# Two groups of unused products in TensorE's waits, in a graph network kernel on one Trainium2 core

## The chip, the core and the metric

The kernel runs on one core of a Trainium2 chip. The metric is the device time of one execution in microseconds. The engines are TensorE (PE in the profile; PEld is its weight load), VectorE (DVE), ScalarE (ACT), GpSimd (POOL) and SyncE (SP), which here only issues DMAs. TensorE's clock has two levels, 1.2 and 2.4 GHz; the profile gives the granted clock as a share of the full one.

## What is computed

Two layers on a graph of 256 nodes with 512 features each and 4352 edges (sorted by destination, self loops among them). The first is a normalised adjacency applied to `relu(layernorm(x)) @ W`. The second gathers node channels for each edge, multiplies them with the output of a small filter net on the edge's attributes and with the edge's vector, and adds the results up at a node.

```
h = relu(layernorm(x));  adj = min(count(src, dst) symmetric, 1) + I, scaled by 1/sqrt(deg) on both sides
x = x + adj @ (h @ W0) + bias0
h = relu(layernorm(x))
hs = h[:, :128] @ w_in_s;  hv = (h[:, 128:] as [128, 3]) @ w_in_v        # node channels
f  = ssp(edge_attr_20 @ W1 + b1) @ W2 + b2, times edge_weight            # filter net
edge products of hs[dst], hv[dst] with edge_attr_4 and f, of which 8 of 16 columns are used
agg = segment_sum(edge products, src)
x = x + [ssp(agg_s @ w_f2o1_s) @ w_f2o2_s, agg_v @ w_f2o1_v @ w_f2o2_v]
```

## The kernel before

Each engine has a program of its own, written out by hand, with semaphores between them. There is no loop over cores and no planner: the order in each engine's program is the order of execution. Edges lie on the partitions, in T = 34 tiles of 128; four tiles make a group, so there are NG = 9 groups. Gathers and scatters are matrix products with one-hot tiles that VectorE makes.

TensorE's program, in order:

- Eight products of `warmup`, a tile of zeros (L494), as soon as VectorE has set it (L363). They go into bank 0, which nobody reads.
- `adjacency` (L500): for each edge tile two products of one-hot tiles, added up in banks 4 and 5. Tiles 0 and 1 first. Then a wait for the DMAs of `f_sb` and `w1_sb`, the filter net's input and first weights, and then tiles 2 to 5.
- `hidden` (L511): the filter net's first layer, three products of up to 512 columns.
- Transposes of the first normed features (L520), tiles 6 to 11 of the adjacency, the first layer's product (L528) with the rest of the adjacency (12 to 33) in its midst.
- VectorE turns the finished adjacency into `CI` (L393); TensorE transposes it (L564); VectorE takes the maximum and the degree (L398). GpSimd raises that to the power -1/2 (L321), ScalarE and VectorE split the scaled product into two parts (L247, L416), and TensorE applies the adjacency (L572).
- One product of output weights (L578), and `filters(0)` and `filters(1)`: each is one product for b2 (L549, 512 columns, bf16) and four for W2 (L552, 256 columns each).
- `transposes` (L588) of the second normed features. Those of half 0 wait for `neg_h2`, which ScalarE makes at L253 from VectorE's residual sum (L426), and for the copy of the output weights.
- `node_channels(0)` (L595, 32 columns each), `filters(2)`, `node_channels(1)`, `filters(3)`, `filters(4)`.
- A loop over groups: `gather(g)` (L618, 16 records for a group), `filters(g + 4)`, `scatter(g - 2)` (L634). `gather(0)` waits until ScalarE has scaled both halves of H (L270), whose scale is made by GpSimd (L332, L334) from ScalarE's sums of squares (L260). Gathers go into banks 0, 1 and 7, so the first use of bank 0 after the first layer's product is `gather(0)`.
- The output products.

VectorE multiplies each gathered group with its filter (L451 to L458) and weights a filter group three ahead (L176 to L178); GpSimd does that for groups 0 and 1. A two-pass f32 product shows as two records.

Of the kernel before, what the change touches and what calls it, by code (L numbers as in the profile page):

```python
# [5 lines left out]
def gnn_preln_kernel(nc, x, idx, dst_row, f_t, yr, w0, bias0, w1, w2, b2, w_in, w_o1s, w_o1vt, w_o2s, w_o2v,  # L6
# [8 lines left out]
    P = 128  # L15
# [16 lines left out]
    WARM = 8  # L32
# [18 lines left out]
    def tiles(g):  # L51
        return min(TG, T - TG * g)

    ctx = ExitStack()
    with ctx:
        def sb(name, shape, dt=fp32):
            return ctx.enter_context(nc.sbuf_tensor(name, shape, dt))
# [63 lines left out]
        warmup = sb("warmup", [P, 512], bf16)  # L121
# [12 lines left out]
        bank = [ctx.enter_context(nc.psum_tensor(f"bank{i}", [P, 512], fp32)) for i in range(8)]  # L134
# [15 lines left out]
        def wave(t):  # L150

            return next(i for i, (t0, t1) in enumerate(WAVES) if t0 <= t < t1) + 1
# [5 lines left out]
        def weighted(g):  # L158

            return (q["WY0"], g + 1) if g < EARLY else (q["WY"], g - EARLY + 1)  # L160
# [22 lines left out]
        @block.sync  # L183
        def _(sp):
            sp.dma_start(idx_sb[:], idx).then_inc(d_idx, 16)
            sp.dma_start(x_sb[:, :, :], x.rearrange("(a p) d -> p a d", p=P)).then_inc(d_x, 16)
            sp.dma_start(w0_sb[:, :, :], w0.rearrange("(k p) n -> p k n", p=P)).then_inc(d_w0, 16)
            sp.dma_start(eye_sb[:, :, :], eye).then_inc(d_eye, 16)
            sp.dma_start(b0_sb[:], bias0.broadcast_to((P, D))).then_inc(d_b0, 16)
            sp.dma_start(win_sb[:], w_in).then_inc(d_win, 16)  # L190
            sp.dma_start(o1s_sb[:], w_o1s).then_inc(d_o1s, 16)
            sp.dma_start(dst_bc[:], dst_row.broadcast_to((P, E))).then_inc(d_dst, 16)
            sp.dma_start(o1vt_sb[:], w_o1vt).then_inc(d_o1v, 16)
            sp.dma_start(o2s_sb[:], w_o2s).then_inc(d_o2s, 16)
            sp.dma_start(o2v_sb[:], w_o2v).then_inc(d_o2v, 16)

            for a in range(NH):
                sp.wait_ge(q["ov"], a + 1)
                sp.dma_start(out[a * P:(a + 1) * P, B:], o_sb[:, a, B:]).then_inc(d_out, 16)
            sp.wait_ge(d_out, 16 * (NH + 1))  # L200
# [288 lines left out]
        @block.tensor  # L489
        def _(pe):  # L490

            pe.wait_ge(q["warmup"], 1)
            for _ in range(WARM):
                nc.tensor.matmul(bank[0][:, :], warmup[:, 0:P], warmup[:], start=True, stop=True)  # L494

            def adjacency(ts):
                for t in ts:
                    pe.wait_ge(q["onehot"], wave(t))
                    for a in range(NH):
                        last = nc.tensor.matmul(bank[4 + a][:, 0:N], Os[:, t, a * P:(a + 1) * P], Od[:, t, :],  # L500
                                                start=(t == 0), stop=(t == T - 1))
                if t == T - 1:
                    last.then_inc(q["adj"], 1)

            adjacency(range(0, 2))
            pe.wait_ge(d_f, 16)
            pe.wait_ge(d_w1, 16)

# [23 lines left out]
            def filters(g):  # L532
                n = tiles(g)
                if g == 0:
                    pe.wait_ge(q["hXlo"], 1)
                    pe.wait_ge(q["hYlo"], 1)
                    pe.wait_ge(q["w2lo"], 1)
                    pe.wait_ge(q["b2p"], 3)
                    pe.wait_ge(q["ones"], 1)
                if g == 1:  # L540
                    pe.wait_ge(q["A"], NH)
                if g == 2:
                    pe.wait_ge(q["h2T0"], 1)
                if 3 <= g < 3 + EARLY:
                    pe.wait_ge(q["Wsb"], g - 2)
                elif g >= 3 + EARLY:
                    pe.wait_ge(*weighted(g - 3))
                ps = fbank[g][:, 0:n * P]
                nc.tensor.matmul(ps, ones[:], b2p[:].unsqueeze(1).broadcast_to((96, n, P)), start=True, stop=False)  # L549
                for i, stack in enumerate((hX, hY)[0:n // 2]):  # L550
                    for part in (w2_hi, w2_lo):
                        last = nc.tensor.matmul(ps[:, 2 * P * i:2 * P * (i + 1)], stack[:, g * P:(g + 1) * P], part[:],  # L552
                                                start=False, stop=(2 * i + 2 == n and part is w2_lo))
                last.then_inc(q["W"], 1)
# [13 lines left out]
            for p, (part, ready) in enumerate(((hW_hi, "hW_hi"), (hW_lo, "hW_lo"))):  # L568
                for b in range(NH):
                    pe.wait_ge(q[ready], b + 1)  # L570
                    for a in range(NH):
                        last = nc.tensor.matmul(bank[4 + a][:, :], A[:, b, a * P:(a + 1) * P], part[:, b, :],  # L572
                                                start=(b == 0 and p == 0), stop=(b == NH - 1 and p == 1))
# [4 lines left out]
            nc.tensor.matmul(bank[6][:, 0:B], o1vt_sb[:], o2v_sb[:], start=True, stop=True).then_inc(q["wc"], 1)  # L578
            filters(0)
            filters(1)  # L580

            def transposes(a):
                pe.wait_ge(q[("neg_h2", "h2")[a]], 1)
                if a == 0:
                    pe.wait_ge(q["wcs"], 1)
                for k in range(4):
                    src = h2[:, a, 0:B] if k == 0 else h2[:, a, B:].rearrange("p (b c) -> p c b", c=3)[:, k - 1, :]
                    last = nc.tensor.transpose(bank[6 + a][:, k * P:(k + 1) * P], src, id_sb)  # L588
                last.then_inc(q["tp2"], 1)
# [66 lines left out]
            for a in range(NH):  # L656
                n = slice(a * P, (a + 1) * P)
# [3 lines left out]
                                 stop=True).then_inc(q["fin"], 1)  # L661
            pe.wait_ge(q["os1T"], 1)
            for a in range(NH):
                n = slice(a * P, (a + 1) * P)
# [71 lines left out]
```

## Time and profile before

| | us |
|---|---|
| median of 2 timed runs | 87.95 |
| the two runs | 86.7, 89.2 |
| the profiled execution, its own time | 86.2 |
| its span, from the first to the last instruction | 84.1 |
| mean granted TensorE clock in it | 0.913 |
| TensorE busy | 72.4 (86%) |
| VectorE busy | 61.5 (73%) |
| ScalarE busy | 35.1 (42%) |
| GpSimd busy | 41.1 (49%) |

The time is 2.1 us longer than the span. A record's duration includes the engine's latency, so neighbouring matmul records overlap: the spacing of their starts tells what one costs in a row. The granted clock is read for a stretch, as a mean; 1.00 is 2.4 GHz and 0.50 is 1.2 GHz.

### The profile page before, as it was taken

How to read it: one execution, taken by the hardware profiler on the slowest of the kernel's cores; microseconds unless marked ns; L12 is line 12 of the kernel's file. 1: busy time of each engine (PE TensorE's matmuls, PEld its weight loads, DVE VectorE, ACT ScalarE, POOL GpSimd, SP SyncE). 2: the span in 40 equal slices, each digit the busy share in tenths (PEclk: the TensorE clock that was granted, in tenths of full speed). 3: DMA queues.
4: the chain of work that ended last, by engine and by line, in shares of the span. 5: the costliest groups of instructions: out<-in, count | busy, mean ns of one | idle time of the engine just before them, and what ended most of it. 6: DMA issues, size and time to landing. Idle time of an engine off the chain costs nothing.

```text
span 84.1 us, 1304 instructions
## 1 busy us (share of the span) xinstructions
PE 72.4 (86%) x477; PEld 60.7 (72%) x477; DVE 61.5 (73%) x135; ACT 35.1 (42%) x55; POOL 41.1 (49%) x39
## 2 busy tenths in 40 slices
PE   4940999999998970599999999999999999999830
PEld 1310749488452660499899999999999999999620
DVE  1736999993379999698100999999999684791480
ACT  0230029915504920961600235274855747550610
POOL 2000009995029990079960386697777867600000
PEclk9999579999999999855556999999999999999997
DMA  1899999920000000000000000000000000000024
GB/s 27 208 263 371 359 431 397 392 82 8 0 0 0 0 0 0 0 0 0 0 0 0 12 0 0 0 0 0 0 8 0 4 0 0 0 0 0 8 93 156
DMA packets 3482, 5.93 MB, mean 70 GB/s; under 512 B 588, under 2 KB 2368, under 8 KB 3348
## 3 DMA queue, kind: packets, MB, share of 16 engines
q1 hardware_dynamic: 2320, 4.89, 16.7%
q10 hardware_dynamic: 1156, 0.96, 3.8%
q8 instruction: 4, 0.07, 0.3%
q14 instruction: 2, 0.02, 0.1%
HBM read 5.32 MB, written 0.52 MB: 69 GB/s over the span
## 4 chain that ended last, share of the span: by engine, by line
PE 69%; DVE 13%; DMA 8%; ACT 3%; issue 3%; ACTq 1%
PE bank L618 20%; PE bank L634 19%; PE bank L500 9%; DMA w_sb<-w 8%; PE bank L552 5%; PE bank L528 4%; PE bank L595 4%; DVE OdT L407 4%; PE bank L511 3%; PE bank L549 2%; DVE hW_lo L416 2%; DVE hY L413 2%; DVE hX L412 2%; PE bank L520 1%; ACT h L253 1%
## 5 line engine op out<-in xcount | busy, mean ns | idle before, releaser
L618 PE MATMUL bank<-H,OdT 128*128 128x128 f32 x136 | 17.8, 289 | 0.0
L618 PEld LDWEIGHTS bank<-H,OdT 128*128 128x128 f32 x136 | 17.3, 206 | 0.0
L634 PE MATMUL bank<-OsR,Mh 128*128 128x256 f32 x68 | 16.8, 287 | 0.0
L634 PE MATMUL bank<-OsR,Ml 128*128 128x256 f32 x68 | 16.5, 284 | 0.0
L344 POOL TENSOR_TENSOR Ml<-dst_bc,Mh 128x512 fp32r<-128x512 f32 x8 | 10.3, 1283 | 9.1 <-ACT Mh L280 9.1
L634 PEld LDWEIGHTS bank<-OsR,Ml 128*128 128x128 f32 x68 | 12.9, 190 | 0.0
L634 PEld LDWEIGHTS bank<-OsR,Mh 128*128 128x128 f32 x68 | 12.8, 188 | 0.0
L500 PE MATMUL bank<-OdT,Os 128*128 128x256 bf16 x68 | 8.9, 289 | 3.2 <-DMA w_sb<-w 3.2
L304 POOL TENSOR_SCALAR o1s_sb<-o1s_sb 32x128 f32<-32x128 f32 x1 | 5.8, 5756 | 11.8 <-DMA o1s_sb<-w_o1s 11.8
L500 PEld LDWEIGHTS bank<-OdT,Os 128*128 128x128 bf16 x68 | 7.0, 104 | 5.6 <-issue 4.3
L451 DVE TENSOR_TENSOR dst_bc<-bank,WY 128x256 f32<-128x256 f32 (+1 forms) x9 | 3.6, 400 | 8.6 <-PE bank L618 8.6
L348 POOL TENSOR_TENSOR Ml<-dst_bc,Mh 128x512 fp32r<-128x512 f32 x7 | 9.0, 1289 | 1.5 <-ACT Mh L282 1.5
L280 ACT ACTIVATE Mh<-dst_bc 128x512 fp32r<-128x512 f32 (+1 forms) x9 | 5.5, 607 | 10.0 <-DVE dst_bc L452 10.0
L242 ACT ACTIVATE OsR<-Os 128x1024 fp32r<-128x1024 bf16 (+1 forms) x9 | 8.9, 1000 | 0.0
L282 ACT ACTIVATE Mh<-dst_bc 128x512 fp32r<-128x512 f32 (+1 forms) x9 | 5.5, 607 | 7.4 <-DVE dst_bc L458 7.4
L528 PE MATMUL bank<-w_sb,h1T 128*128 128x512 f32 x16 | 7.4, 596 | 0.0
L407 DVE TENSOR_SCALAR OdT<-dst_bc,id_iota 128x2176 f32<-128x2176 int32 x4 | 6.7, 1727 | 0.0
L359 DVE TENSOR_TENSOR Os<-iota_r,idp 128x512 bf16<-128x512 bf16 (+3 forms) x7 | 5.6, 800 | 0.1
L359 DVE TENSOR_TENSOR OdT<-iota_r,idp 128x512 bf16<-128x512 bf16 (+3 forms) x7 | 5.6, 799 | 0.0
L321 POOL TENSOR_TENSOR scales<-deg,neghalf 128x2 f32<-128x2 f32 x2 | 3.2, 1612 | 4.4 <-issue 4.4
L552 PE MATMUL bank<-w_hi,hX 128*128 128x256 f32 x9 | 5.0, 561 | 0.0
L458 DVE TENSOR_REDUCE dst_bc<-dst_bc 128x128 f32<-128x384 f32 (+1 forms) x9 | 5.0, 557 | 0.0
(109 smaller groups left out, 129.7 us busy)
## 6 DMA issues: line engine op xcount, KB each, us to landing
dst_bc<-dst_row SPq DMA_DIRECT2D x1, 2176.0 KB, 13.0
w_sb<-w SPq DMA_DIRECT2D x1, 1024.0 KB, 9.0
x_sb<-x SPq DMA_DIRECT2D x1, 512.0 KB, 5.8
out<-x_sb SPq DMA_DIRECT2D x2, 192.0 KB, 1.9
f_sb<-f_t ACTq DMA_DIRECT2D x1, 378.0 KB
b_sb<-bias SPq DMA_DIRECT2D x1, 256.0 KB, 9.5
eye_sb<-eye SPq DMA_DIRECT2D x1, 128.0 KB, 9.1
w_sb<-w ACTq DMA_DIRECT2D x1, 128.0 KB, 8.0
```

What stands on the lines that cost most here:

```text
L242: nc.scalar.activation(OsR[:, g % RG, 0:n, :], Os[:, t0:t0 + n, :], ACT.Copy).then_inc(q["OsR"], 1)
L280: nc.scalar.activation(Mh[:, o, 1, 0:n, :], M[:, o, 1, 0:n, :], ACT.Copy).then_inc(q["MhB"], 1)
L304: nc.gpsimd.tensor_scalar(o1s_sb[F:2 * F, :], o1s_sb[F:2 * F, :], IS3, 0.0, ALU.mult, ALU.add).then_inc(q["o1"], 1)
L344: nc.gpsimd.tensor_tensor(Ml[:, o, 1, 0:n, :], M[:, o, 1, 0:n, :], Mh[:, o, 1, 0:n, :].bitcast(fp32), ALU.subtract).then_inc(q["MlB"], 1)
L348: nc.gpsimd.tensor_tensor(Ml[:, o, 0, 0:n, :], M[:, o, 0, 0:n, :], Mh[:, o, 0, 0:n, :].bitcast(fp32), ALU.subtract).then_inc(q["MlA"], 1)
L359: last = nc.vector.tensor_tensor(into[:, t0:t1, :].rearrange("p t (h k) -> p t h k", k=2), nodes, of_edge, ALU.is_equal)
L407: nc.vector.tensor_scalar(OdT[:, a, lo:hi], dst_bc[:, lo:hi], iota_c[:, a:a + 1], None, ALU.is_equal).then_inc(q["OdT"], 1)
L500: last = nc.tensor.matmul(bank[4 + a][:, 0:N], Os[:, t, a * P:(a + 1) * P], Od[:, t, :], start=(t == 0), stop=(t == T - 1))
L528: last = nc.tensor.matmul(bank[a][:, :], h1T[:, a, k, :], w0_sb[:, k, :], start=(k == 0), stop=(k == KD - 1))
L552: last = nc.tensor.matmul(ps[:, 2 * P * i:2 * P * (i + 1)], stack[:, g * P:(g + 1) * P], part[:], start=False, stop=(2 * i + 2 == n and pa ...
L618: last = nc.tensor.matmul(gbank[g % RG][:, j * C:(j + 1) * C], OdT[:, a, t * P:(t + 1) * P], H[:, a, :], start=(a == 0), stop=(a == NH - 1))
L634: last = nc.tensor.matmul(bank[4 + b][:, 0:N], part[:, g % RG, b, j, :], OsR[:, g % RG, j, :], start=(t == 0 and part is Mh), stop=(t == T ...
```

## The change

The loop of the warm-up becomes a helper, `keep_busy(n)`, which issues n of the same products: 128 partitions, 512 columns, bf16, zeros, into bank 0. It is called with 8 as before; with 14 after the adjacency's tiles 0 and 1, ahead of the waits for `f_sb` and `w1_sb`; and with 12 after `filters(1)`, ahead of the second transposes. No wait and no other instruction is changed.

```diff
+            def keep_busy(n):
+                for _ in range(n):
+                    nc.tensor.matmul(bank[0][:, :], warmup[:, 0:P], warmup[:], start=True, stop=True)
+
             pe.wait_ge(q["warmup"], 1)
-            for _ in range(WARM):
-                nc.tensor.matmul(bank[0][:, :], warmup[:, 0:P], warmup[:], start=True, stop=True)
+            keep_busy(WARM)
...
             adjacency(range(0, 2))
+            keep_busy(14)
             pe.wait_ge(d_f, 16)
             pe.wait_ge(d_w1, 16)
...
             filters(0)
             filters(1)
+            keep_busy(12)
```

## Rows read from the trace of the kernel before

**Rows 1.** The page's clock line, 40 slices of 2.1 us, in tenths.
```profile
PEclk9999579999999999855556999999999999999997
```
**Rows 2.** The chain of waits in order of time: start us, us, what.
```profile
1.90 6.40 DMA w_sb<-w
...
8.38 1.86 PE bank L500 x8
10.25 2.60 PE bank L511 x6
...
35.69 1.89 PE bank L595 x8
37.57 0.43 PE bank L549
38.00 0.85 PE bank L552 x4
38.85 1.55 PE bank L595 x8
...
42.99 4.87 PE bank L618 x32
47.85 0.22 PE bank L549
48.07 0.48 PE bank L552 x4
48.56 1.78 PE bank L618 x16
```
**Rows 3.** TensorE's instructions in order of time: start us, us, line, tiles, count, idle before.
```profile
1.18 3.58 PE L494 MATMUL bank<-warmup 128*128 128x512 bf16 x8 [1.18 <-DVE warmup L363]
4.57 0.63 PE L500 MATMUL bank<-OdT,Os 128*128 128x256 bf16 x4
8.38 1.86 PE L500 MATMUL bank<-OdT,Os 128*128 128x256 bf16 x8 [3.19 <-DMA w_sb<-w]
...
34.24 1.12 PE L588 MATMUL bank<-id_iota,h 128*128 128x128 f32 x8 [3.13 <-ACT h L253]
```
**Rows 4.** Busy time by stretch: from:to, its length, engines (instructions), PEclk, DMA share, GB/s.
```profile
5.20:8.00 2.80, 0.00 (x0) 0.00 (x0) 0.90 (x3) 0.00 (x0) 0.00 (x0) 1.00 1.01 321
...
8.38:11.40 3.02, 3.02 (x10) 1.87 (x11) 2.95 (x7) 0.00 (x0) 0.00 (x0) 0.50 1.10 360
...
31.10:34.20 3.10, 0.02 (x1) 0.00 (x0) 3.06 (x7) 0.72 (x1) 0.52 (x1) 1.00 0.00 0
34.20:35.30 1.10, 1.05 (x8) 0.93 (x8) 0.43 (x1) 1.08 (x3) 0.00 (x0) 1.00 0.00 0
...
35.69:42.99 7.30, 7.30 (x32) 6.94 (x33) 4.28 (x6) 3.12 (x7) 6.67 (x8) 0.50 0.00 0
42.99:45.50 2.51, 2.51 (x13) 2.51 (x13) 0.00 (x0) 0.00 (x0) 0.51 (x1) 0.50 0.00 0
```
**Rows 5.** ScalarE and VectorE in order of time, around 20 to 25 us.
```profile
20.98 1.16 ACT L234 ACTIVATE hY<-za 64x1152 fp32r<-64x1152 f32 x1
...
21.59 0.76 DVE L393 SCALAR_TENSOR_TENSOR CI<-bank,eye_sb 128x256 bf16<-128x256 f32 x2 [1.83 <-PE bank L500]
...
24.54 1.35 DVE L412 TENSOR_TENSOR hX<-za,hX 64x1152 fp32r<-64x1152 f32 x1
```
**Rows 6.** GpSimd and ScalarE in order of time, 37 to 44 us.
```profile
37.48 1.69 POOL L334 TENSOR_TENSOR s<-ve,neghalf 128x2 f32<-128x2 f32 x1
39.20 0.37 ACT L270 ACTIVATE H<-bank,s 128x128 f32<-128x128 f32 x1 [2.08 <-POOL s L334]
...
42.68 0.83 POOL L178 TENSOR_TENSOR WY<-w_sb,y 128x384 f32<-128x384 f32 x1
```
**Rows 7.** VectorE in order of time: the first product of groups 0 and 1.
```profile
46.16 0.42 DVE L451 TENSOR_TENSOR dst_bc<-bank,WY 128x256 f32<-128x256 f32 x1 [5.92 <-PE bank L618]
...
49.59 0.41 DVE L451 TENSOR_TENSOR dst_bc<-bank,WY 128x256 f32<-128x256 f32 x1
```

## Prediction

> **What bounds the kernel now.** I read the page first, then the chain of waits, then TensorE's order of time, then the granted clock by stretch. The page's clock line [rows 1] has two dips to 5 tenths, slices 5 and 6 and slices 17 to 22. The chain [rows 2] shows what stands on the path there. In the first dip it goes from the landing of the filter net's weights straight onto TensorE (8 adjacency products, 6 hidden-layer records); in the second it is TensorE without a break: node channels, filters, node channels, filters, then 32 gather records. From 47.85 us to the end of the scatters the chain is nearly all TensorE, so a microsecond gained ahead of it should reach the end.
>
> Ahead of each dip TensorE stands idle [rows 3]: 3.19 us until the DMA lands, and 3.13 us until ScalarE's negated second norm (L253). The clock by stretch [rows 4] puts this together. It still reads 1.00 through 5.20:8.00 with no matmul at all, and is 0.50 (1.2 GHz) from 8.38 to 11.40, under busy work. It reads 1.00 through 31.10:34.20, nearly idle, and 1.00 in the transposes; then it is 0.50 from 35.69 to 42.99 and on to 45.50, though TensorE is busy all of this time. It falls behind a pause, and then stays low for several microseconds of work. The change fills both pauses with products whose result nobody reads.
>
> **What one filler costs.** It is a bf16 product of 512 columns. The trace has that size at both levels: the b2 product of a filter group (L549) takes 0.43 us in the low stretch and 0.22 us at 47.85 in the high one [rows 2]. The warm-up's own eight take 3.58 us, that is 0.45 each with the tail, the low price [rows 3]. They are products of zeros, too, and the four adjacency products behind them take 0.63 us, less a tail of 0.27, so 0.12 each, against 0.23 each (8 in 1.86) after the first pause [rows 2, 3]. So the clock had risen by 4.6 us, on zeros. That a filler of zeros counts is thus shown here.
>
> **First filler, 14 products.** TensorE is through with the two early adjacency tiles at about 5.0 us (4.57 plus four at 0.12). At 0.22 us each the 14 take 3.1 us, to 8.1; the DMA lands at 8.30 (1.90 + 6.40 [rows 2]). Cost nothing, with 0.2 us of slack: the cover is the DMA wait. At the low price they would take 6.0 us, to 11.0, 2.6 us past the 8.38 at which TensorE now goes on. I take the high price, as the clock is up at 4.6 in this execution. The gain: 3.02 us of the work behind the landing ran at 0.50, which at full clock is 1.5 us. The parts agree: 8 adjacency products go from 1.86 to 8 x 0.12 = 0.96 or a little less, the hidden layer loses the remaining 0.6. Zero is the other bound, if the clock falls anyway.
>
> Does the gain of 1.5 us get through? Next on the path VectorE takes the finished adjacency at 21.59, and it had been idle for 1.83 us by then, waiting for TensorE [rows 5]; 1.5 fits in. ScalarE's high half of hX and hY ends at 22.14 (20.98 + 1.16), and VectorE's subtraction that needs it starts at 24.54 now, 23.0 then [rows 5]: it fits too, by 0.9 us. From there to L253 the chain is VectorE on its own results, which simply start earlier. So **-1.5 us**.
>
> **Second filler, 12 products.** The second filter group's records end at 31.1; its issue ends a little earlier. 12 x 0.22 = 2.6 us, to 33.7 at most; the transposes wait until 34.24 [rows 3]. Cost nothing, 0.5 us of slack (both sides move by 1.5 together). At 0.43 they would take 5.2 us and end 2.1 us late.
> If the clock then stays up, in the old frame of time: the node channels of half 0 start at 35.69 as before. Eight of their records take 1.89 and 1.55 us low [rows 2]. No row has them at full clock. The bounds are half of 1.55, 0.78, and no change at all, 1.55. I take the price of the gather records, 1.78 / 16 = 0.11, so 0.9 for eight, because they too load 128 f32 columns of weights for each record. A filter group is 0.22 + 0.48 = 0.70 instead of 0.43 + 0.85 = 1.28 [rows 2]. The sum of TensorE: 35.69 + 0.9 + 0.7 + 0.9 + 0.7 + 0.7 = 39.6.
>
> What is late next is not TensorE. The gathers need both halves of H scaled (L270), and the scale comes from GpSimd's power (L334), which ends at 37.48 + 1.69 = 39.17 and has no clock to gain [rows 6]. The first scaling starts at 39.20, the second follows; both are done at about 39.9. So gathers start at 39.9 instead of 42.99: **-3.1 us**. The first 32 gather records then cost 2 x 1.78 = 3.56 instead of 4.87: **-1.3 us** [rows 2].
> Does VectorE keep up? It takes 3.43 us for a group (46.16 to 49.59 [rows 7]) against TensorE's 1.78 + 0.70 + 1.9 = 4.4 for gathers, filters and scatters, so TensorE stays the bound. GpSimd's last early weighting ends at 43.5 (42.68 + 0.83 [rows 6]); VectorE wants it for group 1, at 39.9 + 1.8 + 3.4 = 45.1. It fits. Nothing else is queued behind the fillers: they write bank 0, whose readers (L247, L416) are done by 28.7 and which the gathers overwrite.
>
> The sum: -1.5 - 3.1 - 1.3 = -5.9 us. The profiled execution took 86.2 us (span 84.1 and 2.1 around it), so 80.3. The two timed runs stand at 86.7 and 89.2, so this execution is the quickest shown. The moment at which the clock changes need not fall on the same instruction in each execution, so I add 0.6 us, near a quarter of the 2.6 us by which the first filler is late at the low price: **80.9 us**.
>
> The Trainium skill ("TensorE: Matmul & The Clock Gate", Part 1) says that the clock's change is not tied to the kernel's start and shifts from run to run. By it the second filler too would meet another moment each time; the sum would stay, its spread would grow.
>
> **Rivals.**
> A, the clock falls again behind the second filler. For it: between the filler's end and the filters lie 0.5 us of pause, 1.1 us of transposes, another short pause, and eight products of 32 columns; and eight transposes alone did not hold it [rows 4]. Against it: the filler leaves only half a microsecond of true pause. If it falls at 35.3 after the start, as now, the work is 1.5 us further on by then: the node channels of half 0 and half of the filters are through at full clock (1.0 and 0.3 us gained). The rest runs as before, the gathers start 2.8 us earlier and their low part costs the same 1.3: 83.4 us. If it falls earlier and nothing is gained there, only the first filler's 1.5 is left: 84.7.
> By the same page (Part 4, on the transpose) transposes do not engage the full clock as other matmuls do. The trace agrees that 1.1 us of them did not hold it; with the filler ahead no run here shows it. By that rule A would come true, 83.4 to 84.7.
>
> B, the first filler's gain is lost: the clock rises late, the 14 run at 0.43 and end at 11.0. What follows runs at full clock and takes 2.9 us instead of 4.46, so it ends at 13.9, 1.1 us later than now (8.38 + 4.46) instead of 1.5 earlier. With the second filler's gain the time is 86.2 + 1.1 - 4.4 = 82.9. Against it: clock up at 4.6 [rows 3].
>
> C, slower: the clock is low in both fillers. The first costs 1.1 net, as in B; the second, at 0.43, ends 2.1 us after L253: +2.1, and the gathers' stretch stays low as now. 86.2 + 3.2 = 89.4. This decides only if the clock is low at 31 us, where the rows next to it read 1.00. A single filler at the low price leaves a gain (B).
>
> D, nothing happens: zeros do not hold the clock at all, both stretches stay low, 86.2 to 88. The warm-up products speak against it [rows 3].
>
> **How the numbers follow.** The forecast has 0.57, A 0.25, B 0.08, D 0.07, C 0.03. The predicted time is the forecast's, 80.9; its own range is 79.8 to 82. The unknown price of the node channels is worth +1.3 us at its upper bound. The range for all reaches up to A's worse end and down half a microsecond below the bare sum: 79.8 to 84.8. A measurement of this kernel can tell about 2% from no change. Against the median of 87.95 that is 86.2 and below for faster: forecast, A and B, 0.90. D is within 2%, 0.07, and C and a bad D 0.03 slower.
>
> **What would show it.** In the changed kernel's profile: the clock line without the dip at slices 5 and 6; 14 more records of L494's kind from about 5.0 to 8.1 at 0.22 each; the adjacency product after the landing at 0.12 spacing; the adjacency handed over at about 20.1. Then 12 records ending about 0.5 us ahead of the transposes; node channels x8 in 0.9 us, gathers starting about 4.6 us earlier than 42.99 (at 38.4), with GpSimd's L334 as the chain's step ahead of them; 16 gather records in 1.78 from the first group on. I am wrong in the first part if the fillers are spaced at 0.43 or the DMA has landed before they end, and in the second if the clock line shows fives behind the transposes.

## The result and the profile after

| | before | after |
|---|---|---|
| median, us | 88.68 (86.68 to 89.2, 10 runs) | 81.07 (80.66 to 81.51, 11 runs) |
| the profiled execution, us | 86.2 | 80.95 |
| its span, us | 84.1 | 78.9 |
| mean granted clock | 0.913 | 0.992 |

The ratio of the times is 0.935, with a 95% interval from 0.932 to 0.937. This ratio, and those below, compare with the quick executions of the kernel before alone (86.6 to 87.8 us); the ratio of the two medians is 0.914. The forecast was 80.9 us. The mechanism came as forecast; the terms of the sum were together 0.7 us too good, and an allowance of 0.6 us for a late first filler made up for it, though only about half of what was missing was such a lateness. Over all runs the executions of the kernel before lie at several levels (near 86.7, 88.8 and 89.6 us, with some between and a few up to 90.2), and the profiled one, at 86.2, is quicker than all of them.

The clock line of the page, against [rows 1]:
```profile
PEclk9999999999999999999999999999999999999996
```
Both dips are gone. The chain of waits after (start us, us, what), against [rows 2]:
```profile
5.62 3.23 PE bank L494 x14
8.86 0.87 PE bank L503 x8
9.73 1.94 PE bank L515 x6
...
32.30 0.73 ACT h L253
...
35.08 1.16 POOL ve L332
...
36.32 1.70 POOL s L334
...
38.04 0.63 ACT H L270 x2
38.67 0.14 issue
38.81 3.81 PE bank L623 x32
42.62 0.22 PE bank L553
42.84 0.48 PE bank L556 x4
```
The adjacency products behind the landing take 0.87 us for eight (1.86 before), the hidden layer 1.94 (2.60). Ahead of the gathers the chain no longer runs over TensorE's node channels and filters, but over GpSimd's two scale steps and ScalarE's scaling, as the working said. The 32 gathers take 3.81 instead of 4.87, and start at 38.81 instead of 42.99. There is no wait for the DMA between the 14 products and the adjacency products (L503) behind them.

TensorE in order of time after (start us, us, line, tiles, count, idle before), against [rows 3]:
```profile
1.18 3.59 PE L494 MATMUL bank<-warmup 128*128 128x512 bf16 x8 [1.18 <-DVE warmup L363]
4.57 1.06 PE L503 MATMUL bank<-OdT,Os 128*128 128x256 bf16 x4
5.42 3.44 PE L494 MATMUL bank<-warmup 128*128 128x512 bf16 x14
8.69 1.04 PE L503 MATMUL bank<-OdT,Os 128*128 128x256 bf16 x8
...
30.01 2.54 PE L494 MATMUL bank<-warmup 128*128 128x512 bf16 x11
33.08 1.12 PE L593 MATMUL bank<-id_iota,h 128*128 128x128 f32 x8 [0.53 <-ACT h L253]
34.53 1.05 PE L600 MATMUL bank<-win_sb,h1T 128*128 128x32 f32 x8 [0.33 <-ACT h1T L263]
```
The second filler (one of its twelve records is missing from the trace) leaves 0.53 us of pause, as worked out. The first begins at 5.42, not 5.0: the four adjacency products ahead of it took 1.06 us in this execution, the low price (0.63 before), so the clock rose later than in the profile of before. VectorE takes the finished adjacency at 20.42, against the 21.59 of [rows 5]:
```profile
20.42 0.75 DVE L393 SCALAR_TENSOR_TENSOR CI<-bank,eye_sb 128x256 bf16<-128x256 f32 x2 [0.74 <-PE bank L503]
```

The busy time by stretch (from:to, length, PE, PEld, DVE, ACT, POOL busy with instructions, PEclk, DMA share, GB/s), against [rows 4]:
```profile
1.20:4.60 3.40, 3.40 (x9) 1.17 (x10) 1.92 (x5) 1.20 (x1) 0.00 (x0) 1.00 0.65 200
5.20:8.00 2.80, 2.80 (x13) 1.31 (x12) 0.98 (x3) 0.00 (x0) 0.00 (x0) 1.00 1.05 334
8.38:11.40 3.02, 3.02 (x17) 1.77 (x15) 2.95 (x6) 0.60 (x1) 0.00 (x0) 1.00 1.16 377
...
34.53:38.70 4.17, 3.95 (x31) 3.61 (x31) 4.17 (x6) 2.10 (x7) 3.54 (x4) 1.00 0.00 0
```
From 8.38 to 11.40 the column reads 1.00 where it read 0.50, and TensorE starts 17 records there instead of 10.

### The profile page after: what moved, and what is told of

Its sections match the earlier page's. It is cut to its first block, busy times and chain, and to the rows that moved or that the text cites. A ratio compares the mean times of both kernels' runs of the same rounds, so it can differ in the third digit from the quotient of the medians.

```text
span 78.9 us, 1355 instructions
## 1 busy us (share of the span) xinstructions
PE 72.5 (92%) x502; PEld 58.4 (74%) x503; DVE 61.4 (78%) x135; ACT 35.0 (44%) x55; POOL 41.0 (52%) x39
## 4 chain that ended last, share of the span: by engine, by line
PE 71%; DVE 14%; ACT 4%; POOL 4%; issue 4%; POOLq 0%
PE bank L639 21%; PE bank L623 20%; PE bank L503 10%; PE bank L494 9%; PE bank L532 4%; DVE OdT L407 4%; PE bank L515 2%; POOL s L334 2%; PE bank L556 2%; ACT za L260 2%; DVE hW_lo L416 2%; DVE hY L413 2%; DVE hX L412 2%; POOL ve L332 1%; PE bank L524 1%
## 5 line engine op out<-in xcount | busy, mean ns | idle before, releaser
L623 PE MATMUL bank<-H,OdT 128*128 128x128 f32 x136 | 16.5, 275 | 0.3 <-ACT H L270 0.3
L639 PE MATMUL bank<-OsR,Ml 128*128 128x256 f32 x68 | 16.6, 285 | 0.0
L623 PEld LDWEIGHTS bank<-H,OdT 128*128 128x128 f32 x136 | 15.9, 192 | 0.5 <-issue 0.5
L494 PE MATMUL bank<-warmup 128*128 128x512 bf16 x33 | 9.6, 448 | 1.2 <-DVE warmup L363 1.2
L503 PE MATMUL bank<-OdT,Os 128*128 128x256 bf16 x68 | 8.5, 281 | 0.0
L503 PEld LDWEIGHTS bank<-OdT,Os 128*128 128x128 bf16 x68 | 6.8, 101 | 2.2 <-issue 1.1
L494 PEld LDWEIGHTS bank<-warmup 128*128 128x128 bf16 x34 | 3.6, 112 | 5.8 <-issue 2.0
```

Source lines behind the costliest of these rows:

```text
L623: last = nc.tensor.matmul(gbank[g % RG][:, j * C:(j + 1) * C], OdT[:, a, t * P:(t + 1) * P], H[:, a, :], start=(a == 0), stop=(a == NH - 1))
L639: last = nc.tensor.matmul(bank[4 + b][:, 0:N], part[:, g % RG, b, j, :], OsR[:, g % RG, j, :], start=(t == 0 and part is Mh), stop=(t == T ...
```

## The experiments

**One filler alone.** Two kernels, each without one of the fillers:
```diff
# e1_first_only
-            keep_busy(12)
# e2_second_only
-            keep_busy(14)
```


> Only the 14 products ahead of the filter net's input; the 12 are left out. Theory (the clock, in two separate stretches): the work after the landing runs at full clock, VectorE takes the adjacency about 1.2 us earlier than the 21.59 of before, the gathers' stretch stays low for some 10 us, and the time is 1.2 to 1.5 us under that of before (85 in an execution like the profiled one of 86.2). Rival 1 (one cause: a clock kept up early also stays up through the second pause): the whole gain, about 81. Rival 2 (the second filler does everything): the time of before.

Measured: 84.85 us (84.63 to 85.03, 4 runs); the kernel before, run beside it, has a median of 88.26 (86.56 to 89.39), and the ratio to its three quick executions is 0.975, interval 0.966 to 0.984. Stretches of its profile, in the columns above:
```profile
33.24:42.44 9.20, 9.20 (x40) 8.54 (x41) 4.87 (x7) 4.56 (x10) 6.67 (x8) 0.50 0.00 0
42.44:42.60 0.16, 0.16 (x2) 0.16 (x2) 0.00 (x0) 0.00 (x0) 0.16 (x1) 0.50 0.00 0
```
The first dip is gone and the second stays: low from 32.5 to 42.7, so a clock kept up early does not carry through the second pause. Rival 1 falls, and so does rival 2.

> Only the 12 products ahead of the second transposes; the 14 are left out. Theory: the first stretch stays at 0.50 as before, the gathers start about 3 us nearer to the second transposes and run at full clock, 4.2 us under before: 82.0 in an execution like the profiled one. If the two timed levels of before (86.7 and 89) come from the first pause, two levels are seen here too, 82 and 84; if from the second, one level only. Rival 1 (gain comes only with TensorE busy throughout): the time of before.

Measured: 82.55 us in one of four executions, the others 85.29 to 85.86. The profiled one took 85.86:
```profile
8.94:18.00 9.06, 9.06 (x31) 6.01 (x32) 8.99 (x14) 3.57 (x7) 4.69 (x1) 0.50 0.99 369
29.00:33.00 4.00, 3.76 (x12) 1.83 (x12) 3.94 (x5) 2.79 (x4) 4.00 (x3) 1.00 0.00 0
34.00:43.00 9.00, 8.18 (x57) 6.14 (x56) 8.18 (x12) 3.68 (x9) 4.28 (x4) 1.00 0.00 0
```
All four are quicker than the quickest of before (86.56), so Rival 1 falls. The second dip is gone, and the first is low through 18.00, where the profile of before had risen again at 11.4. The 82.55 lies 4.2 us under the 86.7 of before, as forecast. So the levels come from the first pause: with it unfilled they are there (82.55 and 85.3 to 85.9), with it filled, in e1, four executions lie within 0.4 us. That they come from the second is thereby refuted.

One of the four is not explained. The execution of 85.29 us has a mean granted clock of 0.994, higher than the 0.979 of the one of 82.55, and took 2.7 us longer. The executions of the kernel before at 88.7 to 89.0 us are alike: 0.93, where those at 86.7 have 0.91. None of them was profiled.

**The kernel before again.**

> The kernel before, profiled once more. Theory: where an execution takes 89 instead of 86.7, one of the two low stretches of the clock is longer by about 5 us (2.4 us lost at half clock), and all else is the same. Rival: the difference lies in DMA or in VectorE's work, with equal clock.

Measured: 89.61 us, mean clock 0.877. Two stretches of it:
```profile
5.30:8.00 2.70, 0.00 (x0) 0.00 (x0) 0.78 (x2) 0.00 (x0) 0.00 (x0) 1.00 1.04 324
...
8.48:18.20 9.72, 9.72 (x34) 6.38 (x35) 9.65 (x16) 4.20 (x8) 5.29 (x1) 0.50 0.96 356
```
The low stretch behind the first pause lasts from 8.1 to 18.3 us, ten instead of 3.4, and VectorE's A (L398), which takes the transposed adjacency, starts at 26.95 instead of 23.53, 3.4 us later. The DMA had landed as before (the adjacency goes on at 8.48 against 8.38), so the rival falls. The expected length was 5 us longer; it was 7.

> The kernel before once more, for the level near 88.8 with a mean clock of 0.93, which no profile shows yet. Theory: there the clock does not rise with the warm-up products at all, so that the early work runs at 1.2 GHz, whatever the clock column reads. 86.7 or 89.6 would be the other two levels.

> The kernel before a third time, a second look for the same level near 88.8: by the theory the early adjacency products and the hidden layer run at half clock there while the clock column reads 1.00.

Measured: 88.11 and 89.72 us; neither is the level that was sought (a mean clock near 0.93 at 88.7 to 89.0 us), which no profile shows, so the theory on it stays untested. The first is a case between, low from about 9.7 to 16.6. TensorE in order of time, and two stretches:
```profile
4.56 1.06 PE L500 MATMUL bank<-OdT,Os 128*128 128x256 bf16 x4
8.62 1.03 PE L500 MATMUL bank<-OdT,Os 128*128 128x256 bf16 x8 [2.99 <-issue]
...
8.60:9.50 0.90, 0.88 (x9) 0.82 (x10) 0.86 (x3) 0.00 (x0) 0.00 (x0) 1.00 1.07 372
10.00:17.00 7.00, 7.00 (x27) 4.78 (x26) 7.00 (x10) 3.92 (x7) 4.04 (x1) 0.53 1.03 398
```
The four early products ran at the low price here and the eight behind the pause at the full one (0.63 and 1.86 in the profile of before), so both the rise and the fall of the clock came later. The second execution was low from 8.0 to 18.2, as e3. So the first pause, of 3 to 4 us, was followed by between 3.4 and 10 us of low clock in different executions of the same program.

**What kind of filler.** The twelve products become transposes of the same zeros:
```diff
-            keep_busy(12)
+            for i in range(44):
+                nc.tensor.transpose(bank[0][:, :].bitcast(bf16)[:, P * (i % 4):P * (i % 4 + 1)], warmup[:, 0:P],
+                                    eye_sb[:, 0, 0:P])
```


> The 12 products are replaced by 44 bf16 transposes of 128 columns of the same zero tile, as many columns and about the same 2.6 us (before's four take 0.06 us each). Theory that transposes count less for the clock, as the Trainium skill's page 'TensorE: Matmul & The Clock Gate' (Part 4) says: the clock falls at the node channels, gathers start late, 83.5 to 85. Rival (any work of TensorE counts): as the changed kernel, 81.

> The 44 transposes in place of the 12 products again, in more executions. If transposes keep the clock as products do: 81 in all of them. If the one execution seen was luck: about 85 in a part of them.

Measured: 80.88 us once, and 81.23 (80.66 to 81.55, 4 runs), ratio to before 0.936 (0.929 to 0.943). TensorE in order of time in e10:
```profile
30.15 2.63 PE L586 MATMUL bank<-eye_sb,warmup 128*128 128x128 bf16 x44
33.44 1.13 PE L595 MATMUL bank<-id_iota,h 128*128 128x128 f32 x8 [0.66 <-ACT h L253]
34.89 1.05 PE L602 MATMUL bank<-win_sb,h1T 128*128 128x32 f32 x8 [0.33 <-ACT h1T L263]
```
The node channels cost 1.05 us, the full-clock price, in both profiles, and all five executions are at 81. With nothing in this pause (e1) all four were at 85. So bf16 transposes kept the clock up here. The Trainium skill ("TensorE: Matmul & The Clock Gate", Part 4) states that the full clock does not engage for transposes; as the theory used it, that they would not hold the clock, these runs contradict it. Two things stay open: the clock was up already, so these runs do not show that transposes would raise it, and since six products are nearly enough in this pause (e6, below), they do not show that a transpose counts as much as a product does. The f32 transposes of the kernel itself were not tried as a filler.

**How many.** One count is changed at a time:
```diff
# e5_first_11:  keep_busy(14) -> keep_busy(11)
# e8_first_7:   keep_busy(14) -> keep_busy(7)
# e6_second_6:  keep_busy(12) -> keep_busy(6)
# e7_second_24: keep_busy(12) -> keep_busy(24)
```


> 11 products in the first pause instead of 14. In the changed kernel's profile the 14 ended at 8.86 while the landing of before was at 8.30. Theory (the last two or three products are late where the clock rises after 4.6): VectorE takes the adjacency up to 0.5 us earlier, 80.6 to 81.0. Rival (three fewer leave a pause in which the clock falls): a low stretch behind 8 us, 82.5 or more in some executions.

Measured: 81.09 us (80.93 to 81.32, 4 runs). No gain, and no dip. The products ended at 7.62 and TensorE then waited until 8.78, so in this execution the landing was later than the 8.30 of before, and 14 would have fitted. It does not tell whether the 14 were late in the profile of after.

> 7 products in the first pause instead of 14, ending near 7 us, with 1.4 us of pause left before the landing. Theory (the pause must be filled nearly to its end): a low stretch behind 8 us in a part of the executions, 82.5 or 85, as with no first filler. Rival (half is enough): about 81, and no lateness where the clock rises late.

Measured: 80.95 us (80.94 to 81.02, 4 runs). TensorE in order of time:
```profile
5.42 2.02 PE L494 MATMUL bank<-warmup 128*128 128x512 bf16 x7
8.66 1.03 PE L503 MATMUL bank<-OdT,Os 128*128 128x256 bf16 x8 [1.23 <-issue]
```
Seven end at 7.44 and leave 1.23 us of pause, and the clock holds in all four. The adjacency goes on at 8.66 here and at 8.69 in the profile of after. That does not show the 14 to be free there, as the data came later in this execution: VectorE's first work on `x_sb` starts at 7.34, and at 6.95 in after. In the medians seven instead of 14 are worth 0.1 us. The rival (half is enough) holds for this pause.

> 6 products in the second pause instead of 12; 1.8 us of pause stay before the transposes. Theory (the pause must be filled nearly to its end): the clock falls behind it as with none, gathers start late, 83.5 to 85 in a part of the executions. Rival (half of the filling is enough): 81 in all of them.

Measured: 80.95, 81.2 and 81.52 us, and once 85.22. The last is the profiled one. Its stretches:
```profile
31.30:33.10 1.80, 0.01 (x1) 0.00 (x0) 1.76 (x6) 0.74 (x2) 0.00 (x0) 1.00 0.00 0
33.10:34.50 1.40, 1.12 (x8) 0.93 (x8) 0.63 (x2) 1.40 (x4) 0.00 (x0) 1.00 0.00 0
34.80:41.60 6.80, 6.80 (x31) 6.44 (x32) 4.03 (x6) 2.86 (x7) 6.42 (x8) 0.50 0.00 0
```
With 1.8 us of pause left ahead of the transposes the clock fell in one execution of four, and that one cost 4 us. Twelve held in all eleven of the changed kernel. Neither the theory nor the rival is right in full: half was enough in three of four.

> 24 products in the second pause instead of 12. Price by the theory: they end at 30.0 + 24 x 0.216 = 35.2 instead of before 33.1, where the transposes could start, and GpSimd's scale hangs on the transposes through ScalarE's second sum of squares: +2.1 us, 83.2. Rival (later steps have slack): under +0.5.

Measured: 83.13 us (82.75 and 83.51), +2.06 against 81.07. TensorE in order of time:
```profile
30.43 5.35 PE L494 MATMUL bank<-warmup 128*128 128x512 bf16 x24
35.62 1.07 PE L593 MATMUL bank<-id_iota,h 128*128 128x128 f32 x8
37.01 1.05 PE L600 MATMUL bank<-win_sb,h1T 128*128 128x32 f32 x8 [0.33 <-ACT h1T L263]
```
The twelve more products cost 2.6 us on the chain, of which the 0.53 us of pause left by the first twelve took its share; the rest, 2.07, agrees with the 2.06 lost. A product that is late costs its whole 0.22 us; nothing behind it has slack. The theory's price held.

**A step further.** With the clock held, GpSimd's sum (L332, 1.16 us) is on the chain. It goes to ScalarE:
```diff
-            keep_busy(14)
+            keep_busy(7)
...
-            nc.gpsimd.tensor_scalar(ve2[:], sq[:], B / D, LN_EPS * D * D * B, ALU.mult, ALU.add).then_inc(q["ve2"], 1)
...
+            nc.scalar.activation(ve2[:], sq[:], ACT.Identity, bias=eps2[:, 0:1], scale=B / D).then_inc(q["ve2"], 1)
```
(`eps2` is a column that GpSimd sets at the start; ScalarE does the sum behind its second square, ahead of L266.)

> 7 and 12 products, and the sum ve2 (L332) goes from GpSimd, where it takes 1.16 us on the chain of the changed kernel, to ScalarE behind its second square. Theory: with the clock held the chain ahead of the gathers is GpSimd's; the power starts about 0.8 us earlier, the gathers then wait for TensorE's own filters and start 0.4 to 0.5 us earlier: 80.5. Rival (the gathers' start no longer sets the end): no change, 81.0.

Measured: 80.52 us (79.94 to 80.77, 4 runs), ratio to before 0.929 (0.926 to 0.933). The run that differs from it by this move alone is e8, with 80.95; each of its four executions (80.94 to 81.02) is slower than each of the four here. The chain of waits around the gathers:
```profile
31.80 0.73 ACT h L254
...
35.77 0.81 PE bank L603 x8
36.58 0.22 PE bank L556
36.80 0.47 PE bank L559 x4
37.27 0.23 PE bank L556
37.50 0.47 PE bank L559 x4
37.97 3.62 PE bank L626 x32
```
GpSimd is off the chain, and TensorE goes from the filters into the gathers without a pause. From ScalarE's second norm (L253, L254 here) to the gathers it is 6.17 us (31.80 to 37.97) against 6.51 after (32.30 to 38.81), and the 32 gathers take 3.62 instead of 3.81: 0.5 us, as forecast. (That the profiled execution is a full microsecond quicker than that of after comes in part from an earlier landing: TensorE goes on at 8.20.) It is the quickest version here.

## Why the prediction was right, and where its sizes were off

**What bounds it, and both causes.** Shown. Each filler alone takes away its own dip and leaves the other (e1, e2). In the time, the second filler is worth 84.85 - 81.07 = 3.8 us (4.4 forecast) and the first 82.55 - 81.07 = 1.5 us (1.5 forecast) in an execution whose first dip is short, 4.8 in one where it is long (85.86).

**The price of a filler.** 0.22 forecast; 5.20 / 24 = 0.217 on the chain of e7:
```profile
30.58 5.20 PE bank L494 x24
```
That zeros count was shown by the fillers themselves. In the profile of after the first 14 took 3.23 us and not 3.1, since the clock rose only as they began; in e1 and e7 the same 14 took 3.02.

**First filler, -1.5 us.** The adjacency was taken over at 20.42 and not 21.59: -1.17. The clock part of the term held: from TensorE's first product behind the wait to that point it is 13.21 us before (8.38 to 21.59) and 11.73 after (8.69 to 20.42), 1.5 less. The step that was mis-sized is the cover, "Cost nothing, with 0.2 us of slack": TensorE went on at 8.69 instead of 8.38. It rested on "the clock is up at 4.6 in this execution", and in the profile of after the clock was not: the filler began at 5.42 instead of 5.0, took 3.23 instead of 3.1, and TensorE went from it into the adjacency without a wait. A later landing is not what the trace shows there. The landing itself does not show where nobody waits for it, but VectorE's first work on the features, which come by another DMA, started no later than before (before, after, and e8 for comparison):
```profile
7.03 0.69 DVE L373 BATCH_NORM_STATS2 st<-x_sb 128x6 f32<-128x512 f32 x1 [2.12 <-DMA x_sb<-x]
6.95 0.69 DVE L373 BATCH_NORM_STATS2 st<-x_sb 128x6 f32<-128x512 f32 x1 [2.07 <-DMA x_sb<-x]
7.34 0.69 DVE L373 BATCH_NORM_STATS2 st<-x_sb 128x6 f32<-128x512 f32 x1 [2.42 <-DMA x_sb<-x]
```
In the eleven profiles in which TensorE does wait for the landing, it goes on 1.26 to 1.38 us behind this start (before 1.35, e8 1.32). An estimate from that: in after it could have gone on at 8.2 to 8.3, so the filler was late by some 0.4 us. In e10 it was late by about as much (9.05, with the features at 7.27), in e1, e6 and e7, where the clock was up early enough, not at all. The landing varies too: TensorE went on between 8.20 (e9) and 9.34 (e7), and a late landing hides such a lateness.

**Second filler, -3.1 us.** From L253 to the gathers it was 9.52 us before (33.47 to 42.99) and is 6.51 after (32.30 to 38.81): -3.0.
```profile
33.47 0.73 ACT h L253
```
The node channels, for which no row stood at full clock, took 0.88 and 0.81 us from their start to the next product (34.53 to 35.41, 36.11 to 36.92); the gather rows' price gave 0.9. GpSimd's scale came in as the next thing late, at the place forecast.

**The gathers, -1.3 us.** They take 3.81, not 3.56: -1.06. The 3.56 was twice a group in a full stream. These start behind a pause, and without the pause (e9) they take 3.62.

**The sum.** -1.17 - 3.0 - 1.06 = -5.2, the 84.1 - 78.9 of the spans; forecast were -5.9. The allowance of 0.6 us for a first filler that is late brought 80.3 to 80.9. In the profiled execution the missing 0.7 is the late first filler (0.3), the restart of the gathers (0.25) and 0.1 of GpSimd's handover. So the allowance had the right reason for half of it, and that its size made up for the other two terms as well is luck. Over all executions the lateness is worth little: seven or eleven fillers in place of fourteen are no quicker beyond 0.1 us (80.95, 81.09).

**Against the median.** The change is worth more against it (7.6 us) than against the profiled execution (5.2), which was one of the quickest: its first dip was the short one. I had taken the two timed runs' distance for a shift of the moment at which the clock changes. That moment does shift (e11), but what parts the profiles at 86.2 and 89.6 us is how long the clock stays low behind the first pause. The spread, which by the prediction's working would grow, shrank, from 2.5 to 0.9 us.

**The rivals.** A (the clock falls behind the second filler) did not come in eleven executions, but did once in four with half the filler, at 85.2, a little above its 83.4 to 84.7. The rule of the Trainium skill that stood behind it ("TensorE: Matmul & The Clock Gate", Part 4) did not come true for bf16 transposes in e4 and e10. B and C need all of a filler's products at the low price; in after only the first of them was, and B's lateness came in part, 0.3 us on the chain against the 2.6 that it takes. D fell with e1 and e2.

## What to carry to other kernels

Where TensorE waits for some 3 us ahead of work that it bounds, read the clock by stretch on both sides of the wait: the loss stands behind the pause, under busy work. Fill the pause with unused products up to just ahead of the earliest time at which the wait can end: too few are free as long as the clock holds (7 of 14 held in four of four executions, 6 of 12 in three of four), each one that ends late costs its full price (+2.06 us for twelve more). Then read the chain again, since another engine (here GpSimd, 0.5 us) is next.

## What the hardware showed that was not expected

- The first pause, of 3 to 4 us, was followed by 3.4, 7 or 10 us of low clock in different executions of the kernel before; the second, of about 3 us, by 10 us in every profile in which it was left empty. What decides it was not tried; filling the pause took the spread away (80.66 to 81.51 us in eleven runs).
- The column of the granted clock reads 1.00 from 1.20 to 4.60 in the profile of after, though the eight products there take 0.45 us each, the low price. There it does not tell the level, the durations do. So the 1.00 beside [rows 3]'s first products says nothing about when the clock rose. Whether the same hides a low stretch in the executions of high mean clock and long time (e2's 85.29 us at 0.994) no profile shows.
- 44 transposes in bf16 kept a clock up that was up already, in five of five executions.
